# Reordering the opening of the head loop: value products, row sums, row pieces and turned exponents

## What was changed

Five things are moved or split, all in the opening for batch row 0 but for one that holds for all rows:

- The four value products stand ahead of `last_sums` on PE, and their copies on ACT ahead of the copy of those sums, so also ahead of the turn and the gates of batch row 0.
- On DVE `token_norm(0)` and `gathered(2)` come ahead of `weight_scales(4, 5)`, and `gathered(3)` comes behind `part_rows(0)` and not between `gate_rows(0)` and `sum_rows(0)`.
- `part_rows` raises `s_part` after each of its three pieces, and `compose_rows` waits for each piece by itself, for all batch rows.
- `rows_turn(0)` on PE, and `spread_rows(0)` and `turned_rows(0)` on ACT, move into step 0 of the head loop: behind `scores(0)` and behind `decays(0)`.
- `weighted_values(0)` on DVE moves from step 0 to step 1.

```diff
--- before.py
+++ after.py
@@ -858,9 +858,11 @@
             def part_rows(r):
 
                 p0, p1 = PART[r]
-                link(dve.tensor_copy(part[p0:p1, 0, :], CG[p0:p1]))
+                dve.tensor_copy(part[p0:p1, 0, :], CG[p0:p1]).then_inc(s["s_part"], 1)
+                dve.wait_ge(s["s_part"], 3 * r + 1)
                 link(dve.tensor_tensor(rest[p0:p1], CG[p0:p1], part[p0:p1, 0, :], ALU.subtract))
-                link(dve.tensor_copy(part[p0:p1, 1, :], rest[p0:p1]))
+                dve.tensor_copy(part[p0:p1, 1, :], rest[p0:p1]).then_inc(s["s_part"], 1)
+                dve.wait_ge(s["s_part"], 3 * r + 2)
                 dve.tensor_tensor(part[p0:p1, 2, :], rest[p0:p1], part[p0:p1, 1, :], ALU.subtract)\
                     .then_inc(s["s_part"], 1)
 
@@ -935,15 +937,15 @@
             gathered(0)
             gathered(1)
             ln_stats(0)
+            token_norm(0)
+            gathered(2)
             dve.wait_ge(s["s_gc"], 1)
             weight_scales(4, 5)
-            token_norm(0)
-            gathered(2)
             gate_rows(0)
-            gathered(3)
             sum_rows(0)
             max_rows(0)
             part_rows(0)
+            gathered(3)
             ln_stats(1)
             token_norm(1)
 
@@ -954,8 +956,8 @@
                 if o >= 1:
                     dve.wait_ge(s["s_pv"], 2 * (o - 1) + g // 2 + 1)
                 dve.tensor_tensor(cs[:, g, :], bank[i % 3][:], dcs[:, i % 2, :], ALU.mult).then_inc(s["s_cs"], 1)
-                if i in (0, 9, 18, 23):
-                    weighted_values((0, 9, 18, 23).index(i))
+                if i in (1, 9, 18, 23):
+                    weighted_values((1, 9, 18, 23).index(i))
                 if i in (1, 9):
                     gate_rows(1 + (1, 9).index(i))
                 if i == 1:
@@ -1256,6 +1258,8 @@
                 folded(n, dst)
             for h in range(2):
                 magnitudes(4, h)
+            for b in range(B):
+                folded(2 + B + b, VC[b])
             act.wait_ge(s["s_gctx"], 2)
             act.activation(wt[:, 8:10], bank[1][:, 0:2], ACT.Copy).then_inc(s["s_gc"], 1)
 
@@ -1297,8 +1301,8 @@
 
             def compose_rows(b):
 
-                act.wait_ge(s["s_part"], min(b, 2) + 1)
                 for p in range(3):
+                    act.wait_ge(s["s_part"], 3 * min(b, 2) + p + 1)
                     last = act.activation(CMP[32 * p:32 * (p + 1), b, :], part[32 * b:32 * (b + 1), p, :], ACT.Copy)
                 last.then_inc(s["s_cmp"], 1)
 
@@ -1333,15 +1337,14 @@
 
             queries_copy(0)
             log_rows(0)
-            for b in range(B):
-                folded(2 + B + b, VC[b])
             compose_rows(0)
-            spread_rows(0)
-            turned_rows(0)
 
             for i in range(4 * NO):
                 o, b, at = i // 4, i // 8, i % 8
                 decays(i)
+                if i == 0:
+                    spread_rows(0)
+                    turned_rows(0)
                 if i in (0, 5, 8):
                     queries_copy(1 + (0, 5, 8).index(i))
                 if i in (2, 11):
@@ -1781,14 +1784,11 @@
             folded(1, weight(2), lambda k: W2[:, 3, k, :])
             for b in range(B):
                 folded(2 + b, weight(0), lambda k: CT[:, k, S * b:S * (b + 1)])
+            for b in range(B):
+                folded(2 + B + b, lambda k, m: CT[:, k, S * b + P * m:S * b + P * (m + 1)], lambda k: W2[:, 3, k, :])
             last_sums()
-            pe.wait_ge(s["s_ye"], ST)
-            pe.wait_ge(s["s_xsh"], B)
             tokens_turn(0)
             token_gates(0)
-            for b in range(B):
-                folded(2 + B + b, lambda k, m: CT[:, k, S * b + P * m:S * b + P * (m + 1)], lambda k: W2[:, 3, k, :])
-            rows_turn(0)
             pe.wait_ge(s["s_prec"], 2 + 2 * B)
             pe.wait_ge(s["s_nsel"], 1)
             pe.wait_ge(s["s_gc"], 1)
@@ -1798,6 +1798,8 @@
                 exponents(i)
                 if g in (0, 2):
                     scores(i)
+                if i == 0:
+                    rows_turn(0)
                 if o >= 1 and g < 2:
                     if o == 1 and g == 0:
                         pe.wait_ge(s["s_v1"], 1)
```

## The program it belongs to

```
x = x + tanh(g_xattn[0]) * _L0_xattn_ref(_layernorm(x), ...)      # context as expert weights
x = x + tanh(g_ffn[0])   * _L0_ffn_ref(_layernorm(x), ...)        # 64 experts, 4 per token, plus shared ones
x = x + tanh(g_xattn[1]) * _L1_xattn_ref(_layernorm(x), ctx, ctx, ...)   # mLSTM with 16 heads
x = x + tanh(g_ffn[1])   * _L1_ffn_ref(_layernorm(x), ...)        # low-rank experts
x = x + tanh(g_xattn[2]) * _L2_xattn_ref(_layernorm(x), ...)      # attention over context and tokens
...
```

```
log_f = log_sigmoid(fg);  log_f_cum = cumsum(log_f)               # row sums over the 256 positions
log_D = log_f_cum[t] - log_f_cum[s] + ig[s]   for s <= t, else -inf
max_log_D = max over s;   D = exp(log_D - max_log_D)
C = (q k^T / sqrt(dh)) * D
normalizer = max(|sum of C|, exp(-max_log_D))
h = (C / (normalizer + eps)) v, then a norm over each head
```

## Where the time went without the edit

| | us |
|---|---|
| median of 3 runs | 577.93 |
| lowest, highest | 576.64, 588.85 |
| the profiled execution | 578.67 |
| its span in the profile | 576.9 |
| PE busy | 464.5 (81%) |
| DVE busy | 363.9 (63%) |
| ACT busy | 233.6 (40%) |
| POOL busy | 145.9 (25%) |
| mean granted clock of PE | 0.899 of full speed |

### Its profile

How to read it: one execution, slowest core, us unless ns; L and a number is a source line. 1 busy time by engine, 2 the same in 40 slices (tenths; PEclk the granted TensorE clock), 3 DMA queues, 4 the chain that set the end, 5 groups by cost and what they waited for, 6 DMA issues and landing times.

```text
span 576.9 us, 7510 instructions
## 1 busy us (share of the span) xinstructions
PE 464.5 (81%) x2690; PEld 340.1 (59%) x2690; DVE 363.9 (63%) x1020; ACT 233.6 (40%) x422; POOL 145.9 (25%) x140
## 2 busy tenths in 40 slices
PE   1899978969999928858898679999887864766756
PEld 0688863338888725435565447878664643554545
DVE  6473459933713546496656567435488899799753
ACT  1200010361242624443643312322778743326796
POOL 5000010060892475534053557101000000010000
PEclk9999997995999978786888869999999986897898
DMA  8840250020896420001000200000000000000001
GB/s 276 257 183 1 108 184 1 1 74 18 285 354 217 132 74 24 13 3 37 2 1 1 75 1 1 0 1 0 2 0 1 1 1 0 1 1 0 11 19 45
DMA packets 21077, 34.68 MB, mean 60 GB/s; under 512 B 4935, under 2 KB 16074, under 8 KB 21040
## 3 DMA queue, kind: packets, MB, share of 16 engines
q1 hardware_dynamic: 18736, 30.23, 15.4%
q0 software_dynamic: 2304, 3.97, 2.5%
HBM read 32.32 MB, written 4.19 MB: 63 GB/s over the span
## 4 chain that ended last, share of the span: by engine, by line
PE 42%; DVE 30%; ACT 10%; POOL 8%; issue 7%; DMA 1%; POOLq 0%; DVEq 0%; ACTq 0%
PE bank L1586 5%; PE bank L1477 5%; PE bank L1487 5%; PE bank L1841 3%; PE bank L1608 3%; PE bank L1855 2%; DVE HN L626 2%; POOL WK L560 2%; DVE bnst L616 2%; DVE top L1139 2%; POOL ar L571 2%; PE bank L1518 2%; POOL ph L560 2%; DVE big L1136 2%; PE bank L1597 2%
## 5 line engine op out<-in xcount | busy, mean ns | idle before, releaser
L474 POOL TENSOR_TENSOR rstd<-ve,neghalf 128x2 f32<-128x2 f32 x32 | 23.3, 728 | 268.6 <-DVE ve L621 268.6
L956 DVE TENSOR_TENSOR SH<-bank,HM 128x512 f32<-128x512 f32 x32 | 21.8, 688 | 24.5 <-ACT HM L1317 10.5
L1586 PEld LDWEIGHTS bank<-ph,big 128*128 128x128 f32 x256 | 34.5, 209 | 1.5 <-issue 0.4
L1586 PE MATMUL bank<-ph,big 128*128 128x64 f32 x256 | 33.7, 290 | 0.0
L626 DVE TENSOR_SCALAR HN<-X,mv,rstd 128x256 f32<-128x256 f32 x64 | 28.5, 488 | 7.8 <-POOL rstd L474 7.6
L1317 ACT ACTIVATE HM<-bank 128x512 f32<-128x512 f32 x32 | 19.1, 597 | 33.5 <-PE bank L1695 27.9
L1518 PE MATMUL bank<-HT,SH 128*128 128x512 f32 x64 | 32.1, 650 | 0.2 <-DVE HM L761 0.2
L1477 PE MATMUL bank<-HM,CT 128*128 128x256 f32 x128 | 30.9, 405 | 1.2 <-DVE HM L650 1.2
L571 POOL TENSOR_TENSOR ar<-ar,neghalf 128x32 f32<-128x32 f32 x4 | 21.7, 5431 | 39.5 <-DVE ar L920 39.5
L806 DVE TENSOR_TENSOR he<-sil,bank 64x64 f32<-64x64 f32 x32 | 7.0, 218 | 38.3 <-ACT sil L1228 38.0
L1477 PEld LDWEIGHTS bank<-HM,CT 128*128 128x128 f32 x128 | 26.2, 205 | 5.6 <-issue 1.5
(11 more groups left out here) (364 smaller groups left out, 1172.4 us busy)
## 6 DMA issues: line engine op xcount, KB each, us to landing
big<-in_ew SPq DMA_DIRECT2D x16, 768.0 KB, 6.3
y_rows<-ph SPq DMA_DIRECT2D x16, 128.0 KB, 3.1
X<-in_x SPq DMA_DIRECT2D x4, 256.0 KB, 6.4
CT<-in_ctxT SPq DMA_DIRECT2D x1, 1024.0 KB, 7.5
CN<-in_ctx SPq DMA_DIRECT2D x1, 1024.0 KB, 11.5
ar<-in_q2g SPq DMA_DIRECT2D x1, 1024.0 KB, 5.0
ar<-in_q2u SPq DMA_DIRECT2D x1, 1024.0 KB, 7.1
big<-in_q2d SPq DMA_DIRECT2D x1, 1024.0 KB, 10.3
```

The costliest lines, as they stand in the source:

```text
L474: pool.tensor_tensor(rstd[:, b, :], ve[:, b, :], neghalf[:, 0:TB], ALU.pow)\
L956: dve.tensor_tensor(cs[:, g, :], bank[i % 3][:], dcs[:, i % 2, :], ALU.mult).then_inc(s["s_cs"], 1)
L1586: last = pe.matmul(bank[2 + q][:, at + 64 * i:at + 64 * (i + 1)], w[:, k, P * i:P * (i + 1)], xgT[:, q, k, 64 * i:64 * (i + 1)], start=(k ...
```

## Timing with the edit

New time over old: 0.9938, so faster.

The changed kernel took 574.66 us (median; 572.26 to 580.36), the kernel before on the same chip 578.33 us (576.49 to 588.85). The ratio is 0.9938, with a 95% interval of 0.9917 to 0.9960: 3.7 us faster, less than 2%. The forecast was 575.0, in a range of 571.9 to 578.8. The profiled execution took 573.64 us, its span is 571.9.

What follows compares the result with a forecast made beforehand. Neither PE nor DVE bounds the whole; the opening's price is DVE's start at 240.75. Exponents 3.8 us earlier, less 0.8 for late HN and 0.1 for weighted values: -2.9, so 575.0 against the 577.93 median, range 571.9 to 578.8.

Steps and rivals of the forecast that it cites:

- Value products: PE before the turn of batch row 0: they end near 212.0, hidden in 7.54 us of idling, cost 0.
- Row sums, pieces, exponents: Opening, batch row 0: row sums 0.6 us earlier, last piece at 228.19, exponents at 228.9, 3.8 us earlier.
- The late HN: DVE, batch row 1: HN ends at 233.0, 1.5 us later; PE's second turn comes 3.0 us earlier, not 3.8.
- Gathers and POOL: POOL's queue behind batch row 1's power: tile 5 lands at 239.4, wanted at 240.6, 1.2 us slack, cost 0.
- POOL's queue: First rival: POOL bounds the kernel, so the 1.5 us delay reaches tile 5 and all behind: 579.4, chance 0.07.
- the 0.1 us put down for them: DVE ahead of its second gate sum: weighted values, moved to step 1, take 0.1 us off the gain.
- The gates of batch row 1: PE in the opening: 2.2 us, bounds 1.8 and 3.62, if the clock rises when it did in program order.
- the second rival: Cold opening: gates of batch row 1 at half clock throughout, 3.62 for 2.23, 1.4 us back, 576.4; chance 0.18.
- The rest of the program hangs on that: Behind DVE's second gate sum at 240.75: its 2.9 us lead carries through the rest of the program.
- the same lead of about 2.9 us still there past 266: Sign of being right in the profile after: the lead at DVE's second gate sum persists past 266.
- the signs of being wrong: Second gate sum not before 240, DVE waiting for a gather at 240.6, or lead gone after the head loop.
- the clock rule: Idle PE falls to half clock; by it alone the opening's gap loses 1.4 us, but the forecast kept 2.9.

Runs made afterwards that it cites:

- e1: Kernel before with only the split copies (row pieces each raise a semaphore and are copied one by one): 577.73 us, ratio to before 0.9999.
- e3: Changed kernel without the split copies, ACT waiting for all three row pieces: 576.47 us, ratio to before 0.9961.
- e4: Changed kernel with the four value products and their copies back behind the gates of batch row 0: 575.94 us, ratio to before 0.9971.
- e5: Changed kernel with the gather of tile 3 back ahead of the row sums of batch row 0: 574.54 us, ratio to before 0.9940.
- e7: Changed kernel plus 15 useless matmuls between the gates of batch row 0 and the first exponents: 574.68 us, ratio to before 0.9955.
- e2: Kernel before with only batch row 0's turned rows moved behind the first scores and weighted values one step later: 577.42 us, ratio to before 0.9964.
- e6: Changed kernel plus 7 useless matmuls ahead of the turn of tokens of batch row 0: 574.79 us, ratio to before 0.9940.
- e12: e6's kernel once more, no edit, for a second profile: 574.53 us in one execution, at a mean granted clock of 0.892.
- e9: Changed kernel plus useless matmuls: 7 before batch row 0's turn, 18 before the first exponents, three around the turned rows: 572.41 us, ratio to before 0.9932.
- e8: Changed kernel plus useless matmuls: 7 before batch row 0's turn, 17 between its gates and the first exponents: 572.27 us, ratio to before 0.9900.
- e11: e8's kernel once more, no edit: 571.61 us, ratio to before 0.9896.

## Looking back

### Why the forecast came out, and which term was wrong

Starts of after below have 1.90 us added.

- **Value products: right.** They ended at 211.79 (said: near 212), PE still idled 3.60 us for HN (said: 3.5), and the gates of batch row 0 took the same 3.62 us at 0.50. Cost 0. HN of batch row 0 ended where it did, 215.44 against 215.42, so taking the scale out from ahead of it gave nothing either, as said.
- **Row sums, pieces, exponents: right.** Row sums at 223.09 (223.17), last piece done at 228.09 (228.19), exponents at 228.90 (228.9), so 3.79 us earlier (3.8). e1 and e3 show that the pieces carry 1.3 us of it, and only with the products out of the way; e4 that the exponents come 2.4 later without the products' move.
- **The late HN: right.** It ended at 232.90 (233.0) and PE's second turn started at 233.05 (233.05), 0.34 us behind its wait for HN (0.1 to 0.2). That turn is 3.04 us earlier than before: the 0.8 was well sized, and e5 shows that what the gather gives elsewhere about pays for it.
- **Gathers and POOL: right.** The gather of tile 5 went without a wait behind the gate sum, and DVE's HN of batch row 1 still waits 0.85 us for the power. POOL's queue was no bound: the last issue for tile 5 came at 236.44 (236.6), and in the chain of waits DVE's gate sum and the eight additions of tiles 4 and 5 follow each other with 0.02 to 0.04 us between them. The weighted values ended at 237.55 (237.7), 1.50 us ahead of the gate sum, so the 0.1 us put down for them was not paid.

```profile
234.54 1.00 POOL L560 DMA_INDIRECT WK<-y_rows,slot  x1 [0.30 <-issue]
```

- **The gates of batch row 1: wrong.** This is the step "This rests on the clock rising when it did in program order [...] I take 2.2". They took 3.60, at the upper bound of 3.62, so the gate sum came at 239.05 and not 237.8, with a lead of 1.70 and not 2.9. The clock rose 44.5 us behind the key products, before 44.8. With cold first gates it rose between 44.5 and 45.1 in every kernel, whether the exponents came at 34.6 or 38.6. The rise did not move with the matmuls, and the work that was pulled ahead of it paid for that: the gates started 3.06 us earlier than before (235.35 against 238.41) and took 1.37 us longer. This is the second rival, which I had at 0.18, in its price (said: 1.4) and not in its reason or its total: after was at 0.50 from 214.9 on (213.0 in its own time), 6 us before the longer gap began, filling that gap alone (e7) left the gates as they were, and 576.4 did not come.
- **"The rest of the program hangs on that", by the same lead: wrong, in my favour.** At the third gate sum, row 268.75 against 271.62 before, the lead was down to 0.97. So the sign "the same lead of about 2.9 us still there past 266" was not met there; of the signs of being wrong none came, the gate sum stood before 240 and DVE waited for no gather behind it. Then two changes of the clock came to help. The kernel before, in the same part of the loop (busy time by stretch):

```profile
283.50:293.60 10.10, 9.68 (x63) 5.91 (x64) 4.97 (x13) 6.77 (x14) 0.00 (x0) 0.50 0.00 1
293.70:307.30 13.60, 11.91 (x115) 7.92 (x115) 7.52 (x19) 6.01 (x12) 9.76 (x5) 1.00 0.01 1
307.40:310.70 3.30, 3.30 (x25) 2.05 (x20) 2.06 (x7) 0.00 (x0) 0.00 (x0) 0.50 0.02 5
```

Against after's rows above: a stretch at 0.50 that lasted 10.1 us lasts 6.7, and the one of 3.3 us at 307.4 is gone; after stays at 1.00 from 288.1 to 322.1. From the HN that starts 112.66 us behind the key products before, and 111.23 after, to the one at 132.05 and 129.07, the lead went from 1.43 to 2.98. The profiles of the table with cold first gates and a gate sum 0.8 to 1.7 us earlier than before all have the first of these (next rise at 96 instead of 99), and end 2.3 to 3.1 us earlier than before, with little order by what they had at the gate sum. That is how e2's profile, with 0.78 us of lead at the gate sum against after's 1.70, still ended only 0.8 us behind after's. This holds for those executions and not for the kernels: over all executions e2, e3 and e4 have ratios of 0.9964, 0.9961 and 0.9971 against 0.9938 and 0.9940 of after and e5, 1.2 to 1.9 us more, in intervals that overlap. Executions of one kernel differ by as much together with their mean clock: after took 572.26 us at 0.904 and 576.90 at 0.887, and e4's profiled execution, at 0.901, is the fastest of its 12.

So the total, 2.9 forecast and 2.6 to 3.1 in the two profiles (3.7 by the medians), came out, as far as the profiles show, through two errors that cancel: the gates' price, too low by 1.4 us, and a later part of the loop, over which the lead was taken to stay as it was and which gave 2.1 us back (0.97 to 3.10 in after's profile). That the second made good the first is luck. The mechanism up to the gates was right to 0.1 us; behind them the clock decided. The prediction also says that less than 2% can't be told from no change; the 20 executions of each kernel told 3.7 us (0.6%) from none.

On the clock rule: PE idled 7.97 us ahead of the exponents and the opening was cold through the gates of batch row 1, as the Trainium skill, "TensorE: Matmul & The Clock Gate", section "Why this matters for your kernels", would have it. e6 and e12 show the rule best: up over the first gates, the clock fell 28.0 and 27.6 us behind the key products, in that gap. But in after it was down before the gap, and with the gap filled by the products (e4) or by other matmuls (e7) the gates still took 3.23 and 3.62 us. Waits of 0.60 and 1.28 us were left behind the gap in e7; e9, with these filled too and the gap ahead of the first gates, kept the clock at 1.00 over both gates. So for these gates the short waits had to be filled too, and the long one alone did not decide. What paid in time was filling the gap ahead of the first gates and the one behind them together (e8, e11). In the opening nearly all of that is the first gates; why e8 and e11 gave more in time than e6 (0.9900 and 0.9896 against 0.9940, in intervals that overlap a little), with only 0.4 to 0.7 us more at the second gate sum, is not shown.

What stays open: why the stretch at half clock that starts 86 us in lasts 6.9 us in e6's profile and 20.5 in e12's, the same kernel. The runs show that it happens and what it costs, not what sets it. Nor do they show what holds the rise at its distance from the key products, or that a shorter opening is what brings a later fall (e9, e12).

### What to carry to other kernels

When work is moved ahead by a few us in a stretch at half clock, price it at half clock unless the trace shows that the rise comes with the work: the rise may stay where it is. A lead won at one point need not arrive at the end unchanged, so read it at several milestones, counted from an instruction that the change does not touch. Filling PE's waits with useless matmuls can buy a stage back (1.92 for 3.62 us), but in e9 and e12 the clock later stood at half for longer than in e8, so only the whole time, over several executions, decides.

### What was not expected of the hardware

- The rise of the granted clock stood between 44.5 and 45.1 us behind the key products in nine profiles of eight kernels, although the work between differed by up to 3.9 us; with the first gates at full clock (e6, e8, e11, e12) it stood between 41.2 and 41.7.
- In e12 PE was busy for all of 20.30 us, and the granted clock was 0.50 throughout; in e8, at the same place of the loop, it was back at 1.00 after 6.7 us.
- e9, with PE at 1.00 over 35.9 us of the opening, was 0.92 us ahead of e8 at the gate sum and 0.93 us behind at the end.
